# A macaron block on eight cores: the opening in another order, with the first chunk straight through and one weight transfer issued by ScalarE

### What does this kernel compute?

```python
def layernorm(x, eps=1e-05):
    m = jnp.mean(x, axis=-1, keepdims=True)
    v = jnp.var(x, axis=-1, keepdims=True)
    return (x - m) / jnp.sqrt(v + eps)

def ffn(x):                       # w_* = integers / 127
    h = silu(x @ w_gate.T) * (x @ w_up.T)
    return h @ w_down.T

def attention(x):
    xn = layernorm(x) * ln_gamma + ln_beta
    q, k, v = jnp.split(xn @ w_qkv.T, 3, axis=-1)      # 16 heads of 64
    sim = causal_mask((q * 64 ** -0.5) @ k.T)
    out = softmax(sim) @ v
    return out @ w_out.T + b_out

x = x + 0.5 * ffn(layernorm(x))
x = x + attention(layernorm(x))    # the inner norm, on top of the outer one
x = x + 0.5 * ffn(layernorm(x))
```

### Which lines change?

Chunk 0 goes through the first network without waiting for chunk 1, in PE's order and in DVE's. The residual of the first network is no longer added by DVE: ACT scales the input, PE puts it into PSUM by a product with the identity, the down products accumulate on top, the second norm reads the sum from PSUM, and ACT copies it back to SBUF later. Gates and ups of a tile lie in different banks, and the ups no longer wait for silu. In attention the scores of step 0 come ahead of chunk 1's projections, the transposes of the probabilities of pair 0 are interleaved with values and the scores of pair 1, and all of pair 0's normalising is POOL's. POOL's adding of the bias moves into the loop behind pair 1. The gates' weights are loaded by a DMA that ACT issues. The products that warm PE read a constant of ones in place of a tile of zeros that DVE wrote.

```diff
-        zero_bf = sb("zero_bf", [P, SEQ], BF16)
+        ones = nc.const_aps.tensor(1.0, [P, SEQ], BF16)
...
+        xs = sb("xs", [P, QT * P])
...
-        b_in = [[bank[6][:, 0:CT], bank[7][:, 0:CT]], [bank[5][:, CT:], bank[5][:, 0:CT]]]
-        b_down = [[bank[6][:, CT:], bank[7][:, CT:]], [bank[6][:, CT:], bank[7][:, CT:]]]
+        b_in = [[bank[6][:, 0:CT], bank[6][:, CT:]], [bank[5][:, CT:], bank[5][:, 0:CT]]]
+        b_first_sum = [bank[7][:, 0:CT], bank[6][:, 0:CT]]
+        b_down = [bank[6][:, CT:], bank[7][:, CT:]]
         b_sum = [bank[6][:, 0:CT], bank[7][:, 0:CT]]
-        b_gu = [[bank[0], bank[1], bank[2], bank[3], bank[4], bank[5]],
-                [bank[0], bank[1], bank[5], bank[2], bank[3], bank[4]]]
+        b_gu = [[bank[0], bank[1], bank[5]], [bank[2], bank[3], bank[4]]]
...
+        def gate_bank(f, c, j):
+            return bank[j][:, c * CT:(c + 1) * CT] if f == 0 else b_gu[c][j][:, 0:CT]
+        def up_bank(f, c, j):
+            return bank[HJ + j][:, c * CT:(c + 1) * CT] if f == 0 else b_gu[c][j][:, CT:]
...
             load_x(0)
-            load_ffn(0)
             load_x(1)
             load_ffn(1)
             load_ffn(2)
...
             pool.tensor_copy(wdown[:, :], wffn_i[:, 2 * HID:]).then_inc(down_weights_ready, 1)
+            factors(CHUNKS)
+            pool.wait_ge(normed_ready[0], CHUNKS + 1)
             pool.wait_ge(qk_loaded[0], 16)
             pool.tensor_copy(wqk_hi[:, pair_cols(1)], wqk[:, pair_cols(1)]).then_inc(first_wqk_hi_ready, 1)
             pool.wait_ge(first_wqk_hi_ready, 1)
             weights_rest(pair_cols(1))
-            for c in range(CHUNKS):
-                factors(CHUNKS + c)
+            factors(CHUNKS + 1)
             pool.wait_ge(normed_ready[0], 2 * CHUNKS)
             pool.wait_ge(xa_ready, 1)
             pool.tensor_copy(chunk(xa_hi, 0), chunk(xa_f, 0)).then_inc(first_xa_hi_ready, 1)
             pool.wait_ge(first_xa_hi_ready, 1)
             pool.tensor_tensor(chunk(xa_lo, 0), chunk(xa_f, 0), chunk(xa_hi, 0).bitcast(FP32), ALU.subtract).then_inc(first_xa_lo_ready, 1)
-            pool.wait_ge(xa_lo_ready, 1)
-            qk_weights_lo(1)
-            pool.wait_ge(wv_hi_ready, 1)
-            pool.tensor_tensor(wv_lo[:, :], wv[:, value_cols(1)], wv_hi[:, :].bitcast(FP32), ALU.subtract).then_inc(wv_lo_ready, 1)
             def normalise(s):
                 for h in range(2):
...
                         last = pool.tensor_scalar(cols, cols, stat(rrec, s, i, h), 1.0, ALU.mult, ALU.mult)
                     last.then_inc(probs_ready, 1)
-            for s in range(2):
+            for s in range(3):
                 normalise(s)
-            pool.wait_ge(bias_loaded, 16)
-            for c in range(CHUNKS):
-                pool.tensor_tensor(chunk(xres, c), chunk(xres, c), bout[:, :], ALU.add).then_inc(bias_added, 1)
+            qk_weights_lo(1)
+            pool.wait_ge(wv_hi_ready, 1)
+            pool.tensor_tensor(wv_lo[:, :], wv[:, value_cols(1)], wv_hi[:, :].bitcast(FP32), ALU.subtract).then_inc(wv_lo_ready, 1)
             for n in range(LAST):
                 for s in range(3 * n + 3, 3 * n + 6):
                     normalise(s)
+                if n == 1:
+                    pool.wait_ge(bias_loaded, 16)
+                    pool.wait_ge(input_sum_copied, CHUNKS)
+                    for c in range(CHUNKS):
+                        pool.tensor_tensor(chunk(xres, c), chunk(xres, c), bout[:, :], ALU.add).then_inc(bias_added, 1)
                 if n in (0, 2):
...
+            act.dma_start(wffn_i[:, 0:HID], wffn_d[:, 0:HID]).then_inc(ffn_loaded[0], 16)
...
+            def scaled_input(c):
+                act.wait_ge(x_loaded[c], 16)
+                act.activation(chunk(xs, c), chunk(xres, c), ACT.Copy, scale=1.0 / FFN_SCALE).then_inc(input_scaled, 1)
+            def copy_input_sum(c):
+                act.wait_ge(centred_ready, CHUNKS + c + 1)
+                act.activation(chunk(xres, c), b_first_sum[c], ACT.Copy, scale=FFN_SCALE).then_inc(input_sum_copied, 1)
+            scaled_input(0)
             act.wait_ge(ffn_loaded[0], 16)
             act.activation(wffn[:, 0:HID], wffn_i[:, 0:HID], ACT.Copy).then_inc(gate_weights_ready, 1)
             normed(0)
...
             for j in range(HJ):
                 silu(0, j)
             input_hi(1)
+            scaled_input(1)
             for j in range(HJ):
                 silu(1, j)
             load_table(ACT.Exp)
-            qk_weights_hi(1)
...
-            normed(CHUNKS)
             act.wait_ge(vectors_loaded, 16)
             attn_input(0)
-            normed(CHUNKS + 1)
-            early_v(0, b_o)
+            copy_input_sum(0)
             early_queries(0)
-            attn_input(1)
-            early_v(1, b_x)
-            early_queries(1)
+            qk_weights_hi(1)
             act.wait_ge(v_loaded[1], 16)
             act.activation(wv_hi[:, :], wv[:, value_cols(1)], ACT.Copy).then_inc(wv_hi_ready, 1)
-            for s in range(2):
-                exponentials(s, 0)
-                exponentials(s, 1)
+            normed(CHUNKS + 1)
+            copy_input_sum(1)
+            attn_input(1)
+            early_v(0, b_x)
+            exponentials(0, 0)
+            early_queries(1)
+            exponentials(0, 1)
+            early_v(1, b_o)
+            act.wait_ge(early_k_done, 3)
+            act.activation(k_sb[1][:, :], b_x[:, :], ACT.Copy).then_inc(pair_keys_ready, 1)
+            exponentials(1, 0)
+            exponentials(1, 1)
             act.wait_ge(early_q_done, 3)
-            act.activation(q_sb[1][:, :], b_x[:, :], ACT.Copy, scale=SM_SCALE).then_inc(early_q_ready, 1)
+            act.activation(q_sb[1][:, :], b_o[:, :], ACT.Copy, scale=SM_SCALE).then_inc(early_q_ready, 1)
             exponentials(2, 0)
+            copy_probs(0)
             exponentials(2, 1)
-            early_v(2, b_o)
-            early_v(3, b_x)
+            early_v(2, b_x)
+            copy_probs(1)
+            early_v(3, b_o)
+            copy_probs(2)
             for n in range(LAST):
-                for s in range(3 * n, 3 * n + 3):
-                    copy_probs(s)
+                if n > 0:
+                    for s in range(3 * n, 3 * n + 3):
+                        copy_probs(s)
                 exponentials(3 * n + 3, 0)
...
+            def normed_second(i):
+                dve.tensor_scalar(xn[:, i, P:CT], xc[:, i, P:CT], rstd[:, i, 1:2], None, ALU.mult).then_inc(normed_ready[1], 1)
+            FFN_EPS, ATTN_EPS = (1.0, EPS), (1.0 + EPS, (EPS / FFN_SCALE) ** 2)
             def hidden(m, j):
                 f, i = m // CHUNKS, chunk_of(m) * HJ + j
+                dve.wait_ge(silu_ready, HJ * m + j + 1)
                 if f == 0:
                     dve.wait_ge(ups_done, HJ * m + j + 1)
-                else:
-                    dve.wait_ge(silu_ready, HJ * m + j + 1)
-                dve.tensor_tensor(h_f[:, i, :], h_f[:, i, :], b_gu[f][i][:, CT:], ALU.mult).then_inc(hidden_ready, 1)
+                dve.tensor_tensor(h_f[:, i, :], h_f[:, i, :], up_bank(f, chunk_of(m), j), ALU.mult).then_inc(hidden_ready, 1)
             def input_lo(m):
                 f, c = m // CHUNKS, chunk_of(m)
...
                 dve.tensor_tensor(xT_lo[:, c, :], b_in[f][c], xT_hi[:, c, :].bitcast(FP32), ALU.subtract).then_inc(xT_lo_ready, 1)
...
             dve.wait_ge(x_loaded[0], 16)
             norm(0, FFN_EPS)
             normed(0)
             dve.wait_ge(x_loaded[1], 16)
             norm(1, FFN_EPS)
             input_lo(0)
-            normed(1)
             dve.wait_ge(ffn_loaded[1], 16)
             dve.tensor_copy(wffn[:, HID:2 * HID], wffn_i[:, HID:2 * HID]).then_inc(up_weights_ready, 1)
-            input_lo(1)
+            normed(1)
             for j in range(HJ):
                 hidden(0, j)
+            input_lo(1)
             a, b = CHUNKS, CHUNKS + 1
-            ffn_add(0)
+            dve.wait_ge(down_done, 1)
+            norm(a, ATTN_EPS)
             hidden(1, 0)
-            dve.wait_ge(ffn_added, 1)
-            stats(a)
+            normed(a)
+            normed_second(a)
             hidden(1, 1)
-            moments(a)
-            variances(a, ATTN_EPS)
             hidden(1, 2)
-            centred(a)
-            normed(a)
-            ffn_add(1)
-            dve.wait_ge(ffn_added, 2)
-            norm(b, ATTN_EPS)
+            dve.wait_ge(down_done, 2)
+            stats(b)
+            moments(b)
+            variances(b, ATTN_EPS)
+            early_keys(0)
+            centred(b)
             normed(b)
...
-            early_keys(0)
-            second_split()
-            early_keys(1)
             dve.wait_ge(mask_ready, 2)
             maxima(0, 0)
             maxima(0, 1)
+            second_split()
+            early_keys(1)
+            recips(0, 0)
+            recips(0, 1)
             maxima(1, 0)
-            recips(0, 0)
             maxima(1, 1)
-            recips(0, 1)
-            dve.wait_ge(early_k_done, 3)
```

(213 more changed lines are left out.)

1 line of the change is left out of this document (removed).

### What did one profiled run look like?

How to read it: one execution, slowest core, us unless ns; L and a number is a source line. 1 busy time by engine, 2 the same in 40 slices (tenths; PEclk the granted TensorE clock), 3 DMA queues, 4 the chain that set the end, 5 groups by cost and what they waited for, 6 DMA issues and landing times.

```text
span 102.5 us, 2796 instructions; the slowest of 8 cores (101.9 to 102.5 us)
## 1 busy us (share of the span) xinstructions
PE 96.7 (94%) x1039; PEld 76.2 (74%) x1039; DVE 79.1 (77%) x303; ACT 72.9 (71%) x218; POOL 48.4 (47%) x90
## 2 busy tenths in 40 slices
PE   5989989999999999999999999999999999999990
PEld 2378856542758898898889889879879896877880
DVE  1685585598996899879779978989989979278561
ACT  5336935769969759976976996797697698594430
POOL 5332225569709854920984681194087063522000
DMA  2898970000000000000000000000000000000003
GB/s 59 185 215 115 350 279 0 0 10 3 0 0 0 10 0 0 6 0 0 0 6 3 0 0 6 0 0 0 10 0 0 6 0 0 0 6 0 0 0 106
DMA packets 2318, 3.52 MB, mean 34 GB/s; under 512 B 384, under 2 KB 1408, under 8 KB 2304
## 3 DMA queue, kind: packets, MB, share of 16 engines
q1 hardware_dynamic: 2304, 3.34, 12.6%
HBM read 3.08 MB, written 0.26 MB: 33 GB/s over the span
## 4 chain that ended last, share of the span: by engine, by line
PE 80%; DVE 12%; ACT 3%; issue 1%; POOL 1%; DVEq 0%; ACTq 0%
PE bank L879 16%; PE bank L809 13%; PE bank L838 10%; PE bank L687 5%; PE bank L906 5%; PE bank L699 5%; PE bank L751 4%; PE bank L711 4%; PE bank L786 4%; PE bank L689 4%; PE bank L688 4%; DVE bank L565 3%; ACT prob L374 3%; PE bank L894 2%; PE bank L783 2%; DVE pt L576 2%
## 5 line engine op out<-in xcount | busy, mean ns | idle before, releaser
L296 POOL TENSOR_SCALAR prob<-prob,rrec 128x128 f32<-128x128 f32 (+3 forms) x62 | 32.0, 530 | 29.6 <-DVE rrec L571 27.9
L374 ACT ACTIVATE prob<-bank,negm 128x128 f32<-128x128 f32 (+2 forms) x64 | 33.2, 539 | 7.7 <-DVE negm L565 7.5
L565 DVE CUSTOM_DVE_ANT_0 bank<-bank,mask 128x128 f32<-128x128 f32 (+2 forms) x64 | 29.6, 514 | 0.6 <-PE bank L809 0.6
L879 PE MATMUL bank<-pt,v 128*64 128x128 f32 (+1 forms) x288 | 19.4, 287 | 0.1
L879 PEld LDWEIGHTS bank<-pt,v 128*64 128x64 f32 x288 | 16.1, 137 | 3.8 <-issue 2.6
L381 ACT ACTIVATE pt<-bank 128x384 f32<-128x384 f32 (+1 forms) x24 | 11.9, 536 | 5.0 <-PE bank L838 5.0
L576 DVE COPY pt<-bank 128x384 f32<-128x384 f32 (+1 forms) x24 | 13.3, 597 | 2.3 <-PE bank L838 1.9
L374 ACT ACTIVATION_READ_ACCUMULATOR prob<-bank,negm 128x1 f32 x64 | 13.9, 217 | 0.0
L838 PEld LDWEIGHTS bank<-ident,prob 64*128 64x128 f32 x320 | 10.9, 139 | 2.0 <-ACT prob L374 0.8
L838 PE MATMUL bank<-ident,prob 64*128 64x64 f32 x320 | 12.2, 226 | 0.0
L571 DVE RECIPROCAL rrec<-rsum 128x1 f32<-128x1 f32 (+1 forms) x48 | 7.7, 160 | 2.4 <-ACT prob L374 1.7
(11 more groups left out here) (89 smaller groups left out, 170.7 us busy)
## 6 DMA issues: line engine op xcount, KB each, us to landing
wqk<-w_qk SPq DMA_DIRECT2D x4, 256.0 KB, 7.7
wffn_i<-w_ffn SPq DMA_DIRECT2D x3, 192.0 KB, 4.6
wv<-w_v SPq DMA_DIRECT2D x2, 256.0 KB, 7.1
wo<-w_o SPq DMA_DIRECT2D x1, 512.0 KB, 7.3
xres<-x SPq DMA_DIRECT2D x2, 128.0 KB, 2.2
out<-xres SPq DMA_DIRECT2D x2, 128.0 KB, 1.9
bout<-b_out SPq DMA_DIRECT2D x1, 128.0 KB, 7.2
vec<-vectors SPq DMA_DIRECT2D x1, 1.0 KB, 4.4
```

What stands on the lines that cost most here:

```text
L296: last = pool.tensor_scalar(cols, cols, stat(rrec, s, i, h), 1.0, ALU.mult, ALU.mult)
L374: last = act.activation(prob[h][:, s % SLOTS, cols], b_s[s % SLOTS][h][:, cols], ACT.Exp, bias=stat(negm, s, i, h), scale=-1.0, accum_out= ...
L565: last = dve.tensor_tensor_reduce(tile, tile, mask[:, SEQ - P * (q + 1):], scale=-1.0, scalar=-MASKED, op0=ALU.add, op1=ALU.min, accum_out ...
L879: last = pe.matmul(into[half(h), dst], v_sb[:, g, kt, head * DH:(head + 1) * DH], turned.rearrange("p b q -> p (b q)"), start=start and kt ...
```

### How long did it take before?

| | before |
|---|---|
| time, median of 3 runs | 104.33 us (104.25 to 104.56) |
| time of the profiled execution | 104.29 us |
| span of its slowest core | 102.5 us (101.9 to 102.5 over the cores) |
| granted TensorE clock, mean | 0.999 to 1.000 on every core |
| PE busy | 96.7 us, 94% |
| DVE busy | 79.1 us, 77% |
| ACT busy | 72.9 us, 71% |
| POOL busy | 48.4 us, 47% |
| share of PE in the chain that ended last | 80% |
| share of DVE in that chain | 12% |

### What did the forecast say?

The prediction took the chain of waits through PE as the bound, its opening set by chunk 0 leaving the first network. Minus 2.2, about minus 1 and plus 0.4 gave about minus 2.8: 101.5 us, range 100.4 to 103.1.

### What happened to the run time?

About level: a run takes 0.5% more time than it did.

| | before | after |
|---|---|---|
| time, median of 13 runs each, taken side by side | 104.40 us (104.22 to 104.83) | 104.98 us |
| ratio, 95% interval | 1 | 1.005 (1.0033 to 1.0066) |
| time of the profiled execution | 104.29 us | 104.88 us |
| span, fastest to slowest core | 101.9 to 102.5 us | 101.3 to 103.1 us |
| span, mean of the 8 cores | 102.24 us | 102.26 us |

The kernel became slower by half a per cent, where 2.8 us less had been forecast. The mean core did not change; the cores spread apart, and the slowest sets the time.

The account below looks back on a forecast made before the run.

Parts of the forecast that it names:

- chunk 0 straight through the first network: Front: chunk 0's down products wait only for its own hidden tiles; attention transposes start near 12.2, minus 2.2 us.
- scores brought forward: Attention's opening: scores 0 start near 15.5 to 16 instead of 19.62, interleaved with projections; about minus 1 us.
- a residual product on PE: First network: two new residual products, about 0.45 us each, one inside warming; plus 0.4 us in the sum.
- neither is awaited on the chain: Opening loads: gate weights issued on ScalarE go ahead of chunk 1's input, but the chain awaits neither; no cost given.
- The sketch of this stretch: Chunk 0, first network: ups at about 7.9, hidden products from 8.3, down products' end about 9.8, transposes near 12.2 us.
- busy for 5.37 of 5.60 and 9.35 of 9.40 us: Two stretches up to pair 1: PE cannot absorb all the score chain; gains by starting earlier, losing warming and waits.
- The fear on the slower side: ScalarE's longer queue delays chunk 1's transposes and projections, starving PE over 3 us; about 105.0 us; slower given 0.08.
- nothing changes from pair 1 on: From pair 1 to the end: order is the same, so whatever is won at 35.5 should reach the end.

### Why the forecast of a gain was wrong

The forecast was 101.5 us from 104.33, by three terms: chunk 0 straight through the first network (minus 2.2), scores brought forward (minus 1.0), a residual product on PE (plus 0.4). The kernel took 104.98 us, 1.005 times the time before (1.0033 to 1.0066).

**The main cause is the DMA that ScalarE issues.** With the gates' weights back on the sync engine between the two chunks of x, and all of the new order kept, the kernel took 103.27 us (ratio 0.9878, 0.9848 to 0.9908). With ScalarE's issue put into the old kernel alone it took 106.51 (1.0214, 1.0172 to 1.0255). Both queues issue at 0.72 to 0.73 us, and 192 KB of weights then move beside the 128 KB of chunk 0 of x, which had a head start of 0.4 us before. VectorE's first work on chunk 0 (bn_stats) started at 3.44 to 4.73 us, where it started at 2.80 to 3.09. With ScalarE issuing 1 KB in the same place it started at 2.98 to 3.40 and the kernel took 103.40 us: it is the weights' bytes that do it, not the second queue as such. Putting the issue back gains 1.7 us, half of the 3.5 by which the kernel missed the forecast. Even without it the kernel is 1.8 us above the 101.5 forecast.

**The step that failed: "neither is awaited on the chain".** That sentence looked at whether the gates' weights and chunk 1 of x were awaited. It didn't ask what the moved transfer does to the one ahead of it. Chunk 0 of x is the head of everything, but the chain before showed warming products there, since PE fills the wait with them (4.77 us in 13 products):

```profile
1.18 4.77 PE bank L699 x13
```

So the transfer didn't appear in the chain at all, although the first transposes stood right behind it by way of the first norm: on core 3 their input was ready about 0.5 us before they started, and on core 1 PE waited 0.34 us for it. After the change the same chain began with `DMA xres<-x`, 3.98 us.

**A second loss that the forecast left out: TensorE's clock.** The change warms PE with six products of 512 columns and then a product that needs x. With x late, PE stood still for 0.5 to 1.8 us behind the six, and on four of the eight cores nearly all gates of chunk 0 then ran at half clock: 0.21 us a product instead of 0.12, with 0.50 granted in core 3's records. With nine such products in front, and x as late as before, all eight cores had 0.12 and the kernel took 104.16 us (1.0007, 0.9975 to 1.0039), against 104.98. This is worth 0.4 us by the ratios and 0.6 us in the mean core. The old kernel kept PE on its warming products until its first transposes, or on one core to within 0.34 us of them. The run with nine products has both more warming and less waiting, and the wait's length alone doesn't tell which cores are left at half clock (it was 0.51 us on one that was, and 1.30 on one that wasn't).

The Trainium skill's page "TensorE: Matmul & The Clock Gate", in "Part 1: The HAM clock gate", has the array's clock at 1.2 GHz when PE has been idle and at 2.4 GHz when it has been busy; the 0.21 us a product at a granted 0.50 and the 0.12 us at full clock agree with the two levels.

**Chunk 0 straight through: right in mechanism and near in size, where nothing else disturbed it.** From bn_stats to attention's first transposes the old kernel took 11.44 us in the mean. With nine warming products in front, so that no gate ran at half clock, the new order took 9.62, which is 1.8 less. Forecast were minus 2.2 for the front and plus 0.4 for the residual product, and both residual products lie in this stretch, so minus 1.8 together. In the kernel as changed, with the half clock, it took 10.19, 1.25 less. With the gates' weights on the sync engine the mean was 9.91, 1.5 less: on the slowest core the up products waited for weights that landed at 7.87 us. The sketch of this stretch took the weights as given.

**Scores brought forward: no gain at all.** The forecast was minus 1.0; from attention's first transposes to pair 1 it measured plus 0.26 in the mean (20.97 to 21.23). The first scores did come as forecast, 3.2 us behind those transposes on core 3 where they had come 5.2 behind, but that was worth nothing. Core 3 in both kernels, before and after (from:to, length, then busy us of PE first):

```profile
14.47:35.46 20.99, 20.20 (x154) 12.79 (x154) 16.48 (x67) 16.60 (x51) 13.07 (x22) 1.00 0.02 8
```
```profile
15.01:36.22 21.21, 21.09 (x162) 13.54 (x160) 15.27 (x65) 18.65 (x56) 13.52 (x24) 1.00 0.01 3
```

PE had 0.79 us of idle time there, and that was all that could be won; 0.67 of it went. But PE's own work grew by 0.89, as eight down products of chunk 1 now stand behind the transposes (1.08 us on the chain), where they had stood ahead of them. The forecast had noted that PE was busy for 5.37 of 5.60 and 9.35 of 9.40 us and took 1 us off all the same.

**The fear on the slower side was of another thing.** It was that ScalarE's longer queue would starve PE. ScalarE's busy time there rose from 16.60 to 18.65 us, and PE lost 0.12 of 21.21 us. It didn't happen; that this way would have ended at 105.0 us and the kernel took 104.98 is chance.

**Right: nothing changes from pair 1 on** (66.89 and 66.86 us). So what the opening wins or loses reaches the end in full. Of the mean core: plus 1.04 for x, minus 0.65 and minus 0.60 in the first network, plus 0.26 in attention's opening, which sums to plus 0.05 and measured plus 0.02. Against the forecast's minus 2.8 that is 1.04 for x, 0.6 for the clock and 1.26 for attention's opening, 2.9 in all. That the time rose by 0.58 all the same is the spread: the slowest core had the latest x (bn_stats at 4.73 us) and its gates at half clock, 103.1 us, while the fastest had x at 3.60 and full clock, 101.3 us.

What stays open: with the weights on the sync engine but behind both chunks of x the ratio was 0.995, against 0.9878 with them between the chunks (medians 104.16 and 103.27 us), and chunk 0 was only 0.2 later. The trace shows two things behind that rest: on four of eight cores the chain began with the gates' weights, as ScalarE has to convert them before it normalises its half of chunk 0, and the two slowest cores ran their gates at half clock. What each is worth, no run separates.

### What carries over to other kernels?

Before a transfer is given to a second queue, ask what it will move beside, not only who waits for it: if the first input is the head of the program, keep big loads behind it by issuing them later in the same queue, but not later than their own consumer allows, which here was the place between the two chunks. Look for that input in the timeline even where the chain doesn't show it, as warming products can hide it. Warm PE until the data is there on the slowest core, and check by the spacing of the first real products that the clock is up. In a stretch where PE is busy to within 0.8 of 21 us, a reordering can win at most that 0.8, and work moved in has to be counted; on several cores, read the slowest and the spread, not one core.

### What was not expected of the hardware?

- The landing of the first 128 KB is very sensitive to what is issued in the same tenths of a microsecond: with 192 KB on the other queue 0.01 us ahead its bn_stats started at 3.98 us in the mean, with them 0.13 us behind at 3.30, with them behind it in its own queue at 2.99.
- A DMA placed behind ScalarE's table load in program order was issued at 0.86 us, while the load ran from 0.72 to 2.00.
- The profile can show a granted clock of 1.00 in a slow stretch. In the kernel after it does so on core 1 from 8 to 9 us, but the products stood 0.21 us apart as on core 3:

```profile
8.67 0.41 PE L753 MATMUL bank<-xT_hi,wffn 128*128 128x256 f32 x1
8.88 0.41 PE L753 MATMUL bank<-xT_lo,wffn 128*128 128x256 f32 x1
9.10 0.41 PE L753 MATMUL bank<-xT_hi,wffn 128*128 128x256 f32 x1
```
